# Waiting for the four transposes before the NOT gathers, and moving sixteen gathers for maxima into the first two AND blocks

**Profiler page.** How to read it: one execution, slowest core, us unless ns; L and a number is a source line. 1 busy time by engine, 2 the same in 40 slices (tenths; PEclk the granted TensorE clock), 3 DMA queues, 4 the chain that set the end, 5 groups by cost and what they waited for, 6 DMA issues and landing times.

```text
span 2121.1 us, 25963 instructions
## 1 busy us (share of the span) xinstructions
PE 2073.7 (98%) x9184; PEld 929.0 (44%) x9184; DVE 1021.6 (48%) x1299; ACT 535.2 (25%) x634; POOL 637.8 (30%) x601
## 2 busy tenths in 40 slices
PE   8999999999999999889999999999999999999999
PEld 3444444444444444334444443444444444444444
DVE  7775755746656554465356444735652211211112
ACT  2642322313323221221121122213212121111122
POOL 0113322323232332543454344445431110101101
PEclk9999999999999999989999999999999999999999
DMA  8368667576475788875588377737867541815406
GB/s 342 108 172 246 189 191 198 172 236 191 163 217 188 221 236 271 171 157 90 135 183 149 92 131 155 152 110 169 217 181 225 107 105 32 160 40 99 112 21 108
DMA packets 417176, 341.37 MB, mean 161 GB/s; under 512 B 363560, under 2 KB 363944, under 8 KB 409148
## 3 DMA queue, kind: packets, MB, share of 16 engines
q1 hardware_dynamic: 333180, 169.43, 35.9%
q0 software_dynamic: 78336, 146.97, 24.2%
q10 hardware_dynamic: 5568, 23.76, 3.0%
HBM read 348.26 MB, written 50.43 MB: 188 GB/s over the span
## 4 chain that ended last, share of the span: by engine, by line
PE 57%; DMA 23%; DVE 10%; issue 7%; ACT 1%; POOL 1%; POOLq 0%; SPq 0%; DVEq 0%; ACTq 0%
PE mm L659 51%; DMA side<-in_table,stage 9%; DMA rows<-in_table,stage 5%; PE mm L673 5%; DMA Wt<-in_table,stage 3%; DMA Wt<-t_rows,stage 3%; DVE piece L1208 2%; DVE part_max L1208 1%; PE tl L791 1%; DVE few L1208 1%; DVE Wt L1369 1%; DMA X<-in_w2ta 1%; DVE X L1398 1%; DMA X<-halves 1%; DMA t_rows<-acc 0%
## 5 line engine op out<-in xcount | busy, mean ns | idle before, releaser
L659 PE MATMUL mm<-X,W 128*128 128x512 f16 x5952 | 1294.3, 380 | 22.1 <-DMA X<-halves 16.3
L659 PEld LDWEIGHTS mm<-X,W 128*128 128x128 f16 x5952 | 582.0, 98 | 733.8 <-issue 33.9
L659 PE MATMUL mm<-W,Hb 128*128 128x512 f16 x1536 | 336.6, 382 | 7.0 <-ACT acc L969 4.2
L481 POOL DMA_INDIRECT rows<-in_table,stage x160 | 173.7, 1085 | 436.5 <-DVE X L1303 160.0
L659 PEld LDWEIGHTS mm<-W,Hb 128*128 128x128 f16 x1536 | 150.4, 98 | 191.8 <-ACT acc L969 5.8
L1352 DVE TENSOR_TENSOR Hb<-tmp,Hb 128x512 f16<-128x512 f32 x128 | 88.3, 691 | 296.0 <-ACT tmp L1050 278.9
L481 POOL DMA_INDIRECT side<-in_table,stage x128 | 146.3, 1143 | 224.9 <-DVE piece L1208 186.9
L659 PE MATMUL mm<-Hb,Fw 128*128 128x512 f16 x768 | 171.0, 382 | 2.5 <-DVE Hb L1532 2.4
L1369 DVE SCALAR_TENSOR_TENSOR Wt<-rows,few,Wt 128x1024 f32<-128x1024 f32 x80 | 102.6, 1282 | 97.8 <-DMA rows<-in_table,stage 95.1
L1208 DVE TENSOR_REDUCE piece<-side 128x1 f32<-128x1024 f32 x56 | 68.2, 1218 | 164.1 <-DMA side<-in_table,stage 163.9
L1369 DVE SCALAR_TENSOR_TENSOR Wt<-side,few,Wt 128x1024 f32<-128x1024 f32 x80 | 102.8, 1285 | 61.7 <-DMA side<-in_table,stage 51.3
(11 more groups left out here) (184 smaller groups left out, 1349.2 us busy)
## 6 DMA issues: line engine op xcount, KB each, us to landing
X<-in_pair_w SPq DMA_DIRECT2D x16, 1024.0 KB, 9.8
pair_split<-X SPq DMA_DIRECT2D x16, 1024.0 KB
t_rows<-acc ACTq DMA_DIRECT2D x32, 512.0 KB
W<-pair_split SPq DMA_DIRECT2D x16, 1024.0 KB, 8.0
W<-in_wn SPq DMA_DIRECT2D x2, 4096.0 KB, 19.1
Wt<-b_row POOLq DMA_DIRECT2D x16, 512.0 KB, 5.9
rem_split<-rows SPq DMA_DIRECT2D x12, 512.0 KB, 5.9
X<-in_w2ta SPq DMA_DIRECT2D x8, 512.0 KB, 11.6
```

What stands on the lines that cost most here:

```text
L481: return pool.indirect_dma_start(dst, None, source, bass.IndirectOffsetOnAxis(ap=index, axis=0), bounds_check=bound, oob_is_err=False)
L659: last = pe.matmul(bank, a(pa), b(pb), start=(n == 0), stop=(n == 3 * len(pairs) - 1 and not more))
```

**Starting point.**

- median of 3 runs: 2155.04 us (2127.76 to 2159.24)
- profiled execution, its own time: 2122.85 us
- its span: 2121.1 us
- PE busy: 2073.7 us (98%)
- VectorE busy: 1021.6 us (48%)
- ScalarE busy: 535.2 us (25%)
- GpSimd busy: 637.8 us (30%)
- mean granted TensorE clock: 0.991

**Computes.**

```python
e = jnp.stack([tbl_0[ids[:, 0]], ..., tbl_7[ids[:, 7]]], axis=1)      # (2048, 8, 1024)
t = jnp.tanh(jax.nn.relu(x_not @ Wn1 + bn1) @ Wn2 + bn2)              # x_not = e[:, [2, 3]]
iv = e.at[:, [2, 3], :].set(t)
def pair_fuse(pairs, W1, b1, W2, b2):
    v = jnp.concatenate([iv[:, pairs[:, 0]], iv[:, pairs[:, 1]]], axis=-1)
    return jax.nn.relu(v @ W1 + b1) @ W2 + b2
z = (and_out.sum(axis=1) + or_out.sum(axis=1) + jnp.einsum('bfh,f->bh', iv, remaining)) / count
h = jnp.maximum(jnp.concatenate([z, dense_ctx], axis=1) @ W_top1 + b_top1, 0.0)
h = jnp.maximum(h @ W_top2 + b_top2, 0.0)
y = h @ W_top3                                                        # (2048, 1)
```

**Modification.** In the first seven half blocks the gathers for maxima use a ring of three buffers, the third being `halves`. After its first nine such gathers a half block waits until the last of its four transposes has landed, and only then gathers the other seven and the rows of the next, and SyncE issues the four transposes one behind another, between the loads and stores of the pair weights. In the last half block there are no gathers for maxima: its 16 are asked for in AND blocks 0 and 1, eight in each, into the two halves of `acc`, with one on every second step. The scales of the columns 0 to 3 and of the copy of the first block are worked out inside the last NOT half block, and the last column's scales at the end of AND block 1. The first two AND blocks are written out, and the others stay in a loop.

```diff
 SEEN = F * RT
-SEEN_FIRST = [(0,), (1,), (2,), (), (), (), (3,), (4,)]
-SEEN_SECOND = [(5,), (6, 7), (8,), (9, 10), (11,), (12, 13), (14,), (15,)]
+SEEN_RING = 3
+SEEN_IN = [len(range(q, SEEN, SEEN_RING)) for q in range(SEEN_RING)]
+SEEN_FIRST = [(0,), (1, 2), (3,), (4, 5), (6,), (7,), (8,), ()]
+SEEN_SECOND = [(), (), (), (9,), (10, 11), (12,), (13, 14), (15,)]
 TAKE_AT = 5
 FIRST_AT = (1, 2, 3, 5)
-SECOND_AT = (2, 3, 4, 5)
+SECOND_AT = (1, 2, 3, 4)
+LATE = SEEN // NOTS
+LATE_BLOCKS = 2
+LATE_EACH = LATE // LATE_BLOCKS
+LATE_ASK, LATE_KNOWN = 15, 15
...
+        seen = [rows[:, 1, :], side_row, halves[:, :].bitcast(fp32)]
...
             def step_turns(i, j):
                 job_load(i, 2 * j)
-                turn_next(i, j, 0)
+                for t in range(RT):
+                    turn_next(i, j, t)
                 job_store(i, 2 * j)
                 job_load(i, 2 * j + 1)
-                for t in range(1, RT):
-                    turn_next(i, j, t)
                 job_store(i, 2 * j + 1)
...
             step_turns(last, 0)
-            sp.wait_ge(staged, 2 * BLOCKS)
+            sp.wait_ge(staged, 2 * BLOCKS + 1)
             sp.wait_ge(rem_ready, 17)
             sp.dma_start(idx[:, 0:TILES, C_REM:COLS], rem_rows.rearrange("p (t c) -> p t c", c=F + NOTS)).then_inc(rem_ready, 16)
             job_load(last, 2)
-            for t in range(RT - 1):
+            for t in range(RT):
                 turn_next(last, 1, t)
             job_store(last, 2)
             job_load(last, 3)
-            turn_next(last, 1, RT - 1)
             sp.wait_ge(job_stored, 16 * (1 + KT))
+            first_slice(0)
+            first_slice(1)
             for t in range(RT):
-                first_slice(t)
                 turn(not_halves[t], turned_not[t], R0_AND - RT + t, 1, t)
+                if t in (1, RT - 1):
+                    first_slice(2 + t // 2)
...
                     def look(k):
                         n = j * (SEEN // NOTS) + k
                         t, f = n // F, n % F
-                        hold(seen_done, i * SEEN + max(n, 1))
-                        gather(seen[n % 2], table, ALL_ROWS - 1,
-                               stage[:, 0, t, C_ALL + f:C_ALL + f + 1]).then_inc(seen_in[n % 2], 16)
+                        hold(seen_done, i * SEEN + max(n - 1, 1))
+                        if n == 2:
+                            hold(third_clear, 1)
+                        gather(seen[n % SEEN_RING], table, ALL_ROWS - 1,
+                               stage[:, 0, t, C_ALL + f:C_ALL + f + 1]).then_inc(seen_in[n % SEEN_RING], 16)
...
+                    if final:
+                        next_rows(0)
+                        over_partitions(X_JOB, 1, asked + 1, i, 3 * NOTS)
+                        for t in range(1, RT):
+                            next_rows(t)
                         for s in range(2):
                             hold(t_stored[s], 16 * (1 + NOTS * RT // 2))
                         for t in range(RT):
                             first_fresh(t)
-                            look(7 + t)
-                    for k in range(7 + ((RT, 2)[j] if last else 0), SEEN // NOTS):
+                        over_partitions(X_JOB + 1, 1, asked + 2, i, 3 * NOTS)
+                        continue
+                    for k in range(3):
+                        look(k)
+                    over_partitions(X_JOB, 1, asked + 1, i, 3 * NOTS)
+                    for k in range(3, 7):
+                        look(k)
+                    if j == 0:
+                        over_partitions(X_ROW + 1, 2, asked + 2, i, 3 * NOTS)
+                    else:
+                        over_partitions(X_ROW, 1, asked + 2, i, 3 * NOTS)
+                    look(7)
+                    look(8)
+                    hold(turned_not[RT - 1], i * (16 * NOTS) + 16 * (j + 2))
+                    look(9)
+                    look(10)
+                    next_rows(0)
+                    next_rows(1)
+                    look(11)
+                    over_partitions(X_JOB + 1, 1, asked + 3, i, 3 * NOTS)
+                    next_rows(2)
+                    next_rows(3)
+                    at = 12
+                    if last:
+                        for s in range(2):
+                            hold(t_stored[s], 16 * (1 + NOTS * RT // 2))
+                        for t in range(RT):
+                            first_fresh(t)
+                            look(at)
+                            at += 1
+                    for k in range(at, SEEN // NOTS):
                         look(k)
...
+            def look_late(n):
+                if n >= 2:
+                    hold(late_done, n - 1)
+                if n == LATE_EACH:
+                    hold(and_out, 32)
+                gather(acc_rows[:, n % 2, :], table, ALL_ROWS - 1,
+                       late_idx[:, n // F, n % F:n % F + 1]).then_inc(late_in[n % 2], 16)
+
+            def and_block(i, late=False):
...
+                    if late and k % 2 == 0 and k // 2 < LATE_EACH:
+                        look_late(i * LATE_EACH + k // 2)
+                    if late and i == LATE_BLOCKS - 1 and k == LATE_ASK:
+                        over_partitions(X_PREV, 1, 5 + 3 * NOTS * BLOCKS)
+
+            for n in range(LATE_BLOCKS):
+                and_block(n, late=True)
+            with pool.Fori(LATE_BLOCKS, BLOCKS) as i:
+                and_block(i)
...
-                        if bt == (2 if final else 1):
+                        if bt == 2:
...
+                q = n % SEEN_RING
+                dve.wait_ge(seen_in[q], i * (16 * SEEN_IN[q]) + 16 * (n // SEEN_RING + 1))
                 largest(col(piece, n % (SEEN // NOTS)) if n % (SEEN // NOTS) < 15 else col(field_run, 1),
-                        seen[n % 2]).then_inc(seen_done, 1)
+                        seen[q]).then_inc(seen_done, 1)
...
+                        for k in () if final else SEEN_FIRST[m]:
                             see(i, j * (SEEN // NOTS) + k)
                         if m == 1:
                             job_max(2 * j)
                         if m == 2:
                             job_scale(2 * j)
+                        if m == RT and final:
+                            step(V.memset(col(x_max, BLOCKS), 1.0))
+                            step(V.tensor_copy(col(x_max, BLOCKS + 1), col(x_max, 1)))
+                            scales_from(x_up, x_down, x_max)
...
+                            for k in () if final else SEEN_SECOND[n]:
                                 see(i, j * (SEEN // NOTS) + k)
-                            if n == (2 if final else 0):
-                                job_max(2 * j + 1)
                             if final and n in SECOND_AT:
                                 t = SECOND_AT.index(n)
                                 take(not_halves[t], not_rows[:, t, :], col(up, U_FIRST), R0_AND - RT + t)
-                            if n == (4 if final else 2):
+                            if n == (2 if final else 3):
+                                job_max(2 * j + 1)
+                            if final and n == 5:
+                                pair_scales(X_BA1, 0, AND_PAIRS, S_A1, U_FA)
+                                dve.sem_inc(scaled, 1)
+                            if final and n == 7:
+                                rem_scales()
+                                dve.sem_inc(scaled, 1)
+                            if n == 4:
                                 job_scale(2 * j + 1)
-                            if n == (6 if final else 4):
+                            if n == 6:
                                 job_rest(2 * j + 1)
 
+                    if final:
+                        continue
...
+            def see_late(k):
+
+                dve.wait_ge(late_in[k % 2], 16 * (k // 2 + 1))
+                largest(col(piece, k) if k < LATE - 1 else col(field_run, 1), acc_rows[:, k % 2, :]).then_inc(late_done, 1)
+
+            def late_ask():
+
+                dve.wait_ge(late_done, LATE)
+                dve.sem_inc(late_done, (BLOCKS - LATE_BLOCKS) * LATE_EACH)
+                step(V.tensor_reduce(col(field_run, 0), piece[:, 0:LATE - 1], AX.X, ALU.max))
+                step(V.tensor_tensor(col(field_run, 0), col(field_run, 0), col(field_run, 1), ALU.max))
+                step(V.tensor_tensor(col(part_max, X_PREV), col(part_max, X_PREV), col(field_run, 0), ALU.max))
+                dve.sem_inc(max_asked, 1)
+
+            def late_scales():
+
+                dve.wait_ge(max_known, 5 + 3 * NOTS * BLOCKS)
+                step(V.tensor_copy(col(x_max, BLOCKS), col(all_max, X_PREV)))
+                scales_from(x_up, x_down, x_max, BLOCKS, BLOCKS + 1)
+                pair_scales(X_BA1, 0, AND_PAIRS, S_A1, U_FA, BLOCKS, BLOCKS + 1)
+                rem_scales(BLOCKS, BLOCKS + 1)
+                dve.sem_inc(late_scaled, BLOCKS - LATE_BLOCKS)
...
+                        q = pair * KT + m
```

(73 more changed lines are left out.)

2 lines of the change are left out of this document (removed).

**Predicted.** TensorE was taken as the bound, busy 2073.7 of 2121.1 us. Terms 8 + 12 - 4, about 16 us, off the 2155 us median gave 2139, then 8 us lower for shorter executions: 2131 us, between 2102 and 2157.

**Outcome.** The changed kernel takes 2102.09 us (median of 4 runs, 2099.63 to 2114.11). Over the same runs the kernel before took 2141.55 us (2127.76 to 2159.24). Each ratio here compares the fast runs of both kernels alone, while the medians count slow runs too, so a ratio is not the quotient of two medians (here 0.982).

The account below looks back on a forecast made before the run.

Parts of the forecast that it names:

- Those 8 us: Whole kernel: forecast put 8 us lower than 2139 us, because other executions before, down to 2123 us, were shorter.
- About 8 of 14 us come back in the NOT blocks and at the entry: NOT blocks and AND entry: more slack for VectorE returns about 8 us of TensorE's 14 us lost in waits and clock.
- The price that the prediction gave to that clock: NOT blocks, one wait: granted clock of 0.91 over 40 us costs about 3.6 us beside 2.9 us of idle time.
- The chain of row gathers starts 10 to 15 us earlier, and most of 12 us go: Entry to AND blocks: row gathers start perhaps 10 to 15 us earlier, removing most of TensorE's 12.17 us without rows.
- I take off 4 us for the late gathers in AND blocks 0 and 1: AND blocks 0 and 1: eight added gathers and reductions of about 1.2 us each per block cost 4 us.
- The strongest way to the other side: AND blocks 0 and 1: added gathers and slower transposes make new waits of 15 us or more each, time about 2170 us.

**Why the prediction was right, and which of its terms were mis-sized.**

The prediction took about 16 us off a median of 2155 us, and put the time 8 us lower again, at 2131 us, because other executions of the kernel before were shorter. Those 8 us are a guess about the kernel before and no part of the gain. The gain itself came out somewhat larger: 18.8 us between the spans of the two traces, and by the ratio of 0.9877 (0.9838 to 0.9916; 0.9871 a second time) about 26 us of 2128, which is an estimate. That the sum lay so near the traces is partly luck, since its terms missed in both directions. The median of 2102.09 us lay 0.09 us inside the range of 2102 to 2157, which is luck as well; the same kernel had a median of 2098.5 us the second time.

**The main cause.** VectorE works in order, and it no longer stands in waits for gathers ahead of the bias that TensorE's banks need. From 125 to 790 us it waited 184.9 us for gathers of the maxima before and 61.1 us after; TensorE's stops for the tanh, 6.8 us in the NOT blocks and 4.0 us at the entry to the AND blocks, are all gone. The change in the first seven NOT half blocks alone (the NOT part) gave a ratio of 0.9899 (0.9867 to 0.9931); in its trace the waits for these gathers were 74.0 us, the NOT stretch fell from 677.3 to 665.6 us and AND block 0 from 209.1 to 197.8 us. It takes two things together: the third buffer alone gave 0.9983, no difference, and the new order with two buffers (GpSimd's wait for the transposes included) gave 1.0056, slower. Which part of the new order (the places of the gathers and reductions, of the transposes, or of the weights' scales) is needed was not taken apart. How one wait reached TensorE before shows in these rows, right behind the reduction that waited 15.27 us:

```profile
363.11 0.75 DVE L1439 SCALAR_TENSOR_TENSOR mm<-mm,u,rows 128x512 f32<-128x512 f32 x1
...
363.96 0.60 ACT L969 ACTIVATE acc<-mm 128x512 f32<-128x512 f32 x1 [17.73 <-DVE mm L1439]
...
364.61 13.48 PE L659 MATMUL mm<-W,Hb 128*128 128x512 f16 x48 [2.90 <-ACT acc L969]
```

The Trainium skill says on the page "PSUM — Partial Sum Buffer", section "Engine vs sequencer instructions", that "ScalarE/VectorE/GpSimdE queues are strict FIFO"; the trace before agrees, where the bias at 363.11 us stood behind that reduction.

**"About 8 of 14 us come back in the NOT blocks and at the entry": right way, too small.** The NOT stretch alone gave 9.0 us back, and the 4.0 us of stops at the entry went as well. The stretch from 360 to 400 us, where TensorE stopped for 2.9 us and the granted clock was 0.91, now ran without a stop at 1.00. The price that the prediction gave to that clock, 3.6 us beside the stop, counts the stop's own time too: 37.10 busy us at the full rate hold 173 matmuls, 159 ran, and the 14 missing are about 3.1 us, an estimate.

**"The chain of row gathers starts 10 to 15 us earlier, and most of 12 us go": right, and the stretch held more.** Against TensorE's entry the chain started 29.3 us behind before and 11.3 us behind after, 18 us better. AND block 0 fell by 21.0 us: its clock rose from 0.96 to 1.00, and with the 12.17 us went three smaller stops:

```profile
814.64 32.76 PE L752 MATMUL mm<-X,W 128*128 128x512 f16 x144 [3.55 <-ACT acc L969]
...
857.95 10.52 PE L659 MATMUL mm<-X,W 128*128 128x512 f16 x48 [0.19 <-ACT tmp L1008]
870.45 26.06 PE L659 MATMUL mm<-X,W 128*128 128x512 f16 x120 [1.98 <-ACT tmp L1008]
```

The prediction put this gain down to the emptied last half block, and that was enough by itself: with only the end changed (the last half block and the AND blocks) the chain started 11.8 us behind, and the block took 186.5 us. What it missed is that the NOT part alone brings half of it too: with only the first seven half blocks changed the chain started 20.2 us behind, and the block took 197.8 us. The two gains overlap and do not add up.

**"I take off 4 us for the late gathers in AND blocks 0 and 1": the term that was most wrong.** Blocks 1 to 3 gave back 10.9 us, and 8.8 us in the second trace. The place was wrong too. Block 0 paid next to nothing, it ran at 188.1 and 186.5 us in the two traces, and blocks 2 and 3, which hold no late gather, paid most, 8.8 and 12.7 us together in the two traces. Over all traces blocks 1 to 3 sum to 562 to 572 us in the four without the late work (before, NOT part alone, new order with two buffers, third buffer alone) and to 571.6 to 593 us in the four with it. With the late gathers left out and the late scales kept they took 569.0 us, 13.7 less than the whole change. These are single traces, and the ratio without the late gathers (0.9876, 0.98 to 0.9951) does not confirm the cost. Nor is it one wait: in the first trace TensorE waited 10.1 us for transposed rows, in the second 0.3 us for them and 11.5 us for VectorE's part of the hidden values, `Hb`. One mechanism can be read directly. At the end of block 1 VectorE works out the last scales between two `part` additions, from the last reduction at 1157.94 us to the next addition at 1165.24 us:

```profile
1157.94 1.21 DVE L1249 TENSOR_REDUCE few<-acc 128x1 f32<-128x1024 f32 x1
...
1160.53 0.15 DVE L1571 COPY scales<-all_max 128x1 f32<-128x1 f32 x1 [0.66 <-POOL all_max L506]
...
1165.24 1.28 DVE L1413 SCALAR_TENSOR_TENSOR Wt<-rows,few,Wt 128x1024 f32<-128x1024 f32 x1 [0.23 <-DVE scales L1441]
```

The last rows of block 1 come later by that, and so does the start of the next block's gathers, since GpSimd waits for them:

```profile
1190.20 0.25 POOL L631 COPY stage<-idx 128x88 int32 x1 [7.02 <-DVE rows L1344]
```

That is 16.9 us behind TensorE's start of block 2; in the four other traces with the late scales it was 17.0 to 17.4 us, and in the four without them 10.3 to 11.9. Block 2 then took 193.9 to 203.0 us with them, and without them 187.5 to 188.1 us, except for 194.1 in the kernel before. No kernel moved the late scales by themselves, so this cause is read from the traces and not tried. Why block 3 took 191.2 and 197.4 us in the two traces of the whole change, against 186.5 before, stays open.

**The net of the changed end** (the last NOT half block and the AND blocks). Beside the trace of the NOT part alone, the two traces of the whole change have AND block 0 quicker by 9.7 and 11.3 us and blocks 1 to 3 longer by 20.5 and 18.4 us. The ratios do not show such a loss. The changed end alone measured 0.9958 (0.9917 to 1.0), and the whole change (0.9877 and 0.9871) is 0.002 to 0.003 below the NOT part alone (0.9899), inside the intervals. Whether the changed end adds anything on top, or takes something off, is open.

**The hold on the transposes.** GpSimd's wait for the last of the four transposes is the first thing that the change names, and with it taken out again no difference showed: 0.9881 (0.9805 to 0.9957) against 0.9877. That interval leaves room for some 0.8% either way. Transposes landed in a median of 4.3 us with it, 5.9 without it, and 10.2 in the kernel before. The Trainium skill, on the page "DMA: Bandwidth & Descriptors", section "SWDGE vs HWDGE vs iDMA", has GpSimd's gathers and the transfers that SyncE issues on the same 16 engines. The slower landings beside gathers agree with that, but in the changed kernel the transposes had that slack: the NOT stretch was 664.2 us without the wait and 668.3 and 667.8 us with it.

**The strongest way to the other side**, new waits of 15 us or more in blocks 0 and 1 and a time of 2170 us, did not happen: in the two traces of the whole change the longest wait for rows was 7.3 us.

**What to carry to other kernels.**

When an engine that works in order both feeds the bottleneck and consumes slow transfers, look for the transfer wait that stands ahead of the feed, and move the consumption behind it with a buffer more in the same step: either one alone gained nothing here, or lost. Work that is moved off a busy boundary into a steady stage is not sure to be free because the engines there are half idle: here the blocks behind the moved work took 9 to 11 us more than before in both traces of the change. Read a change by stages of the trace, but take more than one trace, since stages with the same code differed by up to 10 us here, and let the ratio over many runs decide. And try each part alone: here two parts each brought 11 and 23 us in AND block 0, and together 21 to 23.

**What the runs showed of the hardware.**

Stops of TensorE cost more than their own length, some in pairs and some single. In the kernel with the new order and two buffers the NOT stretch was 30 us longer than with three buffers (695.6 against 665.6 us), while TensorE's ten stops there were 20.6 us together. In four stretches of 40 us the granted clock was 0.91, and 151 to 165 matmuls ran instead of 187; each held two stops of 1.5 to 3.5 us some 3 us apart, or the end of such a pair. Single stops of 0.8 and 1.7 us in the same kernel left the clock at 1.00. A pair is not needed: single stops of 2.90 us in the kernel before and of 4.01 and 5.32 us with the third buffer alone also came with 0.91 over 40 us. A granted clock of 0.91 over such a stretch is a mixture of the two levels, 2.4 and 1.2 GHz: behind the stop of 2.90 us it was 0.50 from 364 to 368 us and 1.00 again from 372 us on.

Gathers and transposes in flight together were sometimes very slow: with the change's end and the old order in the NOT blocks one gather of a reduction kept VectorE waiting for 22.45 us while two transposes took 38.25 us, and TensorE stopped for 21.8 us; in the trace of the kernel before, with the same order, the longest such wait was 15.3 us and the longest stop of TensorE in the NOT blocks 2.9 us. Which of the two held up the other, no run shows.
